# The latent probabilities are normalised by GpSimd two heads at a time in place of four

## The diff under test

Each half of a unit is now normalised by two instructions, one for heads 0 and 1 and one for heads 2 and 3. The second raises the semaphore. The numbers computed are the same, and so are the waits.

```diff
                 for start, end in self.halves(u)[1]:
-                    pu = self.p[:, u % self.PBUFS, :, start:end]
-                    nc.gpsimd.tensor_tensor(pu, pu, bc(self.rinv[:, u % 4, :], 2, end - start), ALU.mult).then_inc(self.normed.sem, 1)
+                    for j in (0, 2):
+                        pu = self.p[:, u % self.PBUFS, j:j + 2, start:end]
+                        last = nc.gpsimd.tensor_tensor(pu, pu, bc(self.rinv[:, u % 4, j:j + 2], 2, end - start), ALU.mult)
+                    last.then_inc(self.normed.sem, 1)
```

## What the kernel has to compute

```python
q_blhd = jnp.einsum('bld,dhk->blhk', x_bld, Wq)
latent_bll = jnp.einsum('bld,dc->blc', x_bld, Wkv_down)
...
attn = jnp.einsum('bqhd,bkhd->bhqk', q_blhd, k_blhd) / jnp.sqrt(jnp.asarray(HD, dtype=x_bld.dtype))
...
attn = jax.nn.softmax(jnp.where(mask, attn, neg_inf), axis=-1)
y_blhd = jnp.einsum('bhqk,bkhd->bqhd', attn, v_blhd)
return jnp.einsum('bqhd,hdo->bqo', y_blhd, Wout)
```

## Baseline

| | |
|---|---|
| median of three runs | 492.4 us |
| the profiled execution, its own time | 492.16 us |
| its span on the slowest core (core 7) | 490.6 us |
| spans of the eight cores | 483.7 to 490.6 us |
| granted TensorE clock, mean over the span | 0.906 (core 7) to 0.929 (core 4) |
| L1407 on core 7 | 48 instructions from 71.2 to 248.9 us |

### Profiler output for the unedited kernel

How to read it: one execution, slowest core, us unless ns; L and a number is a source line. 1 busy time by engine, 2 the same in 40 slices (tenths; PEclk the granted TensorE clock), 3 DMA queues, 4 the chain that set the end, 5 groups by cost and what they waited for, 6 DMA issues and landing times. The chain is left out here.

```text
span 490.6 us, 11322 instructions; the slowest of 8 cores (483.7 to 490.6 us)
## 1 busy us (share of the span) xinstructions
PE 404.2 (82%) x3669; PEld 284.6 (58%) x3669; DVE 242.2 (49%) x665; ACT 248.8 (51%) x892; POOL 145.4 (30%) x163
## 2 busy tenths in 40 slices
PE   3996389989997997997778089859879989899786
PEld 3974266657885665655566034346664656666665
DVE  2206536696355556769762634445253235442242
ACT  1233546888865585686822034644265366653022
POOL 5112003674524254356530100322020012321010
PEclk8699758999997997899989669967999999999979
DMA  5740011213033636020000000000000000000000
GB/s 159 128 141 1 1 45 43 56 43 79 23 90 61 171 103 159 23 66 3 0 2 1 0 1 1 2 1 1 1 3 1 1 3 3 3 1 3 21 1 21
DMA packets 20520, 18.01 MB, mean 37 GB/s; under 512 B 7536, under 2 KB 15536, under 8 KB 20208
## 3 DMA queue, kind: packets, MB, share of 16 engines
q1 hardware_dynamic: 17584, 13.10, 10.8%
q10 hardware_dynamic: 2880, 4.19, 2.9%
HBM read 7.32 MB, written 2.62 MB: 20 GB/s over the span
## 5 line engine op out<-in xcount | busy, mean ns | idle before, releaser
L1407 POOL TENSOR_TENSOR latent_p<-latent_p,latent_rinv 128x1024 f32<-128x1024 f32 (+1 forms) x48 | 76.8, 1615 | 101.3 <-DVE latent_rinv L1276 101.3
L1351 ACT ACTIVATE latent_p<-bank,latent_nmax 128x128 f32<-128x128 f32 (+3 forms) x128 | 67.4, 543 | 27.3 <-DVE latent_nmax L1271 26.6
L1271 DVE TENSOR_REDUCE latent_nmax<-bank 128x1 f32<-128x384 f32 (+3 forms) x88 | 55.6, 637 | 34.5 <-PE bank L1483 34.2
L1481 PE MATMUL bank<-latent_stack,q_stack 128*128 128x128 f32 (+3 forms) x128 | 54.3, 472 | 10.3 <-DVE lat L1255 6.9
L1855 ACT ACTIVATE local_p<-bank,local_nmax 128x65 f32<-128x65 f32 x128 | 38.7, 319 | 29.5 <-DVE local_nmax L1761 29.3
L1493 PE MATMUL bank<-ident,latent_p 128*128 128x128 f32 x320 | 48.2, 293 | 5.5 <-POOL latent_p L1407 2.3
L1493 PEld LDWEIGHTS bank<-ident,latent_p 128*128 128x128 f32 x320 | 37.9, 151 | 9.5 <-issue 9.4
L1717 POOL TENSOR_TENSOR local_p<-local_p,local_rinv 128x256 f32<-128x256 f32 x32 | 19.4, 618 | 73.4 <-DVE local_rinv L1766 73.4
L1359 ACT COPY latent_pT<-bank 128x512 f32<-128x512 f32 x56 | 32.7, 600 | 15.7 <-PE bank L1493 15.2
L1481 PEld LDWEIGHTS bank<-latent_stack,q_stack 128*128 128x128 f32 x128 | 27.8, 220 | 20.4 <-issue 19.8
L359 PE MATMUL bank<-expert_w,moe_xnT 128*128 128x512 f32 x64 | 35.2, 637 | 5.1 <-ACT moe_wT L329 2.4
(11 more groups left out here) (230 smaller groups left out, 729.9 us busy)
## 6 DMA issues: line engine op xcount, KB each, us to landing
q_stack<-q_high SPq DMA_DIRECT2D x56, 64.0 KB, 2.0
q_stack<-q_low SPq DMA_DIRECT2D x56, 64.0 KB, 2.0
wqkv<-in_L_attn_w_qkv SPq DMA_DIRECT2D x3, 512.0 KB
products_per_g<-fold_buf ACTq DMA_DIRECT2D x1, 1024.0 KB, 6.0
T<-products_per_g ACTq DMA_DIRECT2D x1, 1024.0 KB, 7.9
products_per_h<-fold_buf ACTq DMA_DIRECT2D x1, 1024.0 KB, 5.3
x_res<-in_L_attn_x_bld SPq DMA_DIRECT2D x2, 256.0 KB, 3.9
expert_w<-in_L_ffn_expert_w SPq DMA_DIRECT2D x1, 512.0 KB, 9.4
```

What stands on the lines that cost most here:

```text
L1271: nc.vector.tensor_reduce(self.nmax[:, u % 2, j0:j1], self.scored(u, beat), AX.X, ALU.max, negate=True).then_inc(self.mx.sem, 1)
L1351: nc.scalar.activation(self.p[:, u % self.PBUFS, j, 0:n], self.scored(u, beat)[:, j - j0, :], ACT.Exp, bias=self.nmax[:, u % 2, j:j + 1], ...
L1407: nc.gpsimd.tensor_tensor(pu, pu, bc(self.rinv[:, u % 4, :], 2, end - start), ALU.mult).then_inc(self.normed.sem, 1)
L1481: nc.tensor.matmul(bank[:, j - j0, :], self.qS[:, (b * NG + g) % 2, j, qb * P:(qb + 1) * P], self.latS[:, b, 0:(qb + 1) * P], start=True, ...
```

## Forecast, written ahead of the run

TensorE's queue was the main line, with VectorE's stalls under GpSimd a second path. Place gains less 0.3 us for GpSimd sum to 3.45; with 0.65 for the clock, 492.16 becomes 488.1, as a median 488.3 us; range 484.6 to 491.9.

## On the chip

The edit saved 1.4% of the run time.

Over six runs the changed kernel has a median of 486.65 us, the kernel before, in six, 493.38 us. The ratio is 0.9862 (95% interval 0.9831 to 0.9893): 1.4% or 6.7 us faster. The forecast was 488.3 us, 0.8% faster, with a range of 484.6 to 491.9 that holds the result. The spans of the eight cores in the profile are 480.3 to 486.2 us. (One run of the six, 524.93 us, had a lower clock on the cores of one die; the ratio leaves it out.)

A forecast was written before the change was run, and what follows sets the result against it.

The forecast's parts named there:

- VectorE's stalls are the path, not GpSimd's time: VectorE instructions started under a running GpSimd instruction wait for its end and delay TensorE; GpSimd has 101.4 us idle.
- The handover between pieces: A stalled VectorE instruction gets in between two GpSimd pieces, so it waits for 1.04 us and not 1.9.
- slower rival: GpSimd's next piece keeps the shared port, so VectorE is held as long as now: 493.6 us, chance 0.10.
- GpSimd's added time: 48 more instructions cost GpSimd 7.5 us, nearly all in idle time; TensorE feels 0.3 us beside unit 27.
- wait at unit 27: TensorE's wait of 1.38 us for GpSimd at this unit was to grow by 0.15 us.
- Unit 7: The two L236 end earlier; TensorE's waits of 0.96 and 0.34 us go, less 0.15: gain 1.15 us.
- Unit 14: L1008 ends 0.85 us earlier, and the chain to TensorE's scores with it: gain 0.85 us.
- Unit 21: The first L168 ends earlier but the second meets the second piece: gain 0.1 us of a 2.52 gap.
- Units 27 to 29: Two stalled L236 end earlier; TensorE gains 0.49 + 0.35 less 0.15 of longer GpSimd wait: net 0.7 us.
- Unit 31: L461 and L495 each gain about 0.87 us; the addition L1290 TensorE awaits comes 0.85 us earlier.
- The clock: Behind the 3.37 us gap at unit 31 the low granted clock may not happen: 0 to 1.4 us, 0.65 taken.
- first rival: Clock also holds at unit 14 (2.8 us), or L168 slips in first (1.5): 485.5 to 486.8 us, chance 0.26.

The follow-up runs named there:

- e1_hot: Two heads per GpSimd instruction only in the 8 units beside which VectorE stalled, four elsewhere, against the kernel before: ratio 0.9869, 485.46 us against 492.25.
- e2_cold: Two heads per GpSimd instruction in the other 24 units, four in the 8 units with VectorE stalls, against the kernel before: ratio 0.9995, 491.82 us.
- e5_no_stall: Kernel before with GpSimd untouched; VectorE's L236 additions and L1008 squares replaced by memsets that read nothing: ratio 0.9850, 484.80 us against 491.92.
- e6_mixed: One head per GpSimd instruction in the 8 units with VectorE stalls, four heads in the other 24, against the kernel before: ratio 0.9843, 484.76 us.

## Looking back

### Why the prediction came out as it did

*VectorE's stalls are the path, not GpSimd's time.* Right, and shown from both sides: by e1_hot and e2_cold (where the pieces are) and by e5_no_stall (no pieces, no stall).

*The handover between pieces.* Right. The first L236 of unit 7 goes through after one piece, the second after the next; no L236 is longer than 1149 ns in the changed kernel. The slower rival had this as its deciding point and falls with it.

*GpSimd's added time.* 7.5 us forecast, 7.1 measured. What TensorE feels of it: stretches 16 to 19 and 23 to 26 +0.12 and +0.04, turn 26 to 27 +0.19; 0.35 us against the 0.3 and 0.15 of the sum. One sign failed: the wait at unit 27 was to be 0.15 longer and is 1.36 in place of 1.38.

*The places.* Unit 7: 1.15 forecast, 1.20 + 0.13 measured. Unit 14: 0.85 forecast; turn 13 to 14 fell from 5.52 (the cores at the high clock before) to 4.66, 0.86. Unit 21: 0.1 forecast; the two L168 end 0.11 sooner; the second L168 didn't get in first. Units 27 to 29: 0.7 forecast, 0.78 measured. Unit 31: 0.85 forecast, 0.80 to attend 30, and the wait 1.00 shorter. Even the two small products that were to lose 0.9 us at unit 31 (L455, L457) did, by 0.25 and 0.65 us. Taken together, the stretches that hardly vary between cores give 0.10 + 1.20 + 0.13 + 0.86 + 0.78 + 0.80 - 0.12 - 0.04 = 3.7 us against the forecast sum of 3.45.

*The clock.* This is the step that missed. I gave it 0.65 us, behind unit 31 alone. There it gave nothing on the mean (attend 30 to 31: 4.34 and 4.37): on 7 of 16 cores the low clock was gone, worth 0.87 us (the forecast had named 0.9 there), and on 9 it lasted longer, for 0.73 us more than before. What is over after the 3.7, 2.15 us of the mean span, came from three other places: 0.41 in turn 13 to 14, 1.26 in turn 14 to 16 and 1.62 in the second attention, less 0.87 in turn 19 to 23 and 0.27 elsewhere. The case of the text that fits best is the first rival (485.5 to 486.8, measured 486.65): at unit 14 the high clock returned on most cores, worth 2.0 us in turn 14 to 16 and 0.6 in turn 13 to 14 on each of them, 2.6 against the 2.8 given. That the number falls into this rival's span is luck in part: on the mean the return gave 1.67 us, and the second attention, which the change doesn't touch and which was in no case, 1.62.

*The chances.* The forecast gave "faster by over 1%" 0.37 and "within 1%" 0.60; it was the first. The median lies below the likeliest case's own range of 487.0 to 489.8, because of the term above. The profiled execution (487.72) came close to the 488.1 given for it by luck: its slowest core took 74.6 us from the start to turn 0, where the mean of the eight is 71.4. And the lower end of the range, 484.6, is 0.6 above the sum of the terms named for it: 488.3 less 2.8 and 1.5 is 484.0.

Open: whether the second attention's 1.6 us are caused by this change. That they go with the clock behind unit 31 is seen on all 16 cores of the changed kernel; no run changes the one and leaves the other. Three cores of e2_cold had the shorter time without a gain of the slowest core, all of e5_no_stall's cores have it, and those of e6_mixed don't, although both kernels come to that stage early. What decides it the runs don't show.

### What to carry to other kernels

Here an instruction of one engine that took seven times its usual time at a few places, and ended each time just behind an instruction of another engine, was held by it, even though no semaphore said so. So compare minimum, median and maximum of a line before reading the waits. If the long instruction can't be moved off, cut it: here the held one got in at the next boundary, each cut cost GpSimd about 0.15 us (7.1 us for 48), and only the cuts beside which something stalled were worth making. An engine that is idle for two thirds of the span can still be on the path through what it holds, so its own waits and busy share are no ground to leave it out.

### What the hardware showed that I hadn't expected

- A gain of 0.9 us in one gap came with the high clock in turn 14 to 16 on 10 of 16 cores more, 2.0 us on each, and 0.9 us of that was lost again on the mean some 35 us later. On the 13 cores of the changed kernel with 11.0 us in turn 14 to 16 the granted clock is low for 13.7 us in turn 19 to 23, on 12 of 16 cores before for 10.2 us.
- The same trade is seen between unit 31 and the second attention: 5.07 and 207.5 us, or 3.47 and 208.3 to 210.0.
- The fixed part of this GpSimd instruction can be read off four sizes: 1902 ns for 1024 elements, 1047 for 512, 614 for 256, 398 for 128, that is 1.67 to 1.69 ns an element and about 0.18 us fixed. Two such instructions back to back overlap by some 0.05 us in the rows, so a cut costs less than that, the 0.15 us above.
- 14 matmuls put into the idle gap ahead of the second attention didn't bring it to 207.5 us on all cores (207.3 to 209.5); on core 6, 1.55 us of the gap were still idle behind them.
